# A four-layer graph network on one Trainium2 core: PSUM banks of the neighbour stage, vectors spread by TensorE, and a new order

## The chip, the cores and the metric

The kernel runs on 1 core of one Trainium2 chip. The metric is the time of one execution in device microseconds (us). Before the change it is 1116.02 us (median of three runs, 1114.41 to 1116.51).

## What is computed

64 graphs of 128 nodes with 256 features go through four layers, each with a residual and a layer norm. All weights and the adjacency are shared by the graphs. Cut to what matters:

```python
x = layernorm(x + gat0(x))        # Wh = x W; e = leaky(s_i + d_j); mask; softmax; softmax(e) Wh
x = layernorm(x + gat1(x))        # the same with 128 columns, output [att h, h]
x = layernorm(x + conv(x))        # deg * (x Wi' + b) + adj (x Wj')
x = layernorm(x + gat3(x))        # four heads, elu, output head, elu, then
                                  # y = relu(o w1 + b1) w2 + b2 + o, layernorm(y) * gamma + beta
```

In every attention layer two vectors, a source and a destination, turn the projected features into the two scores of a node. The kernel multiplies them into the weights first (`W a`), so that a projection yields the scores as extra columns.

## The kernel before

The graphs are taken in 32 units of two (`G = 2`). A unit passes through four stages: **a** (the first attention layer: `a_project`, `a_scores`, `a_turn`, `a_mix`), **b** (the second, and the convolution: `b_transpose`, `b_project`, `b_scores`, `b_turn`, `b_mix`, `b_convolve`, `b_conv_project`), **c** (the four heads: `c_transpose`, six thirds of `c_project`, `c_scores`, `c_turn`, `c_mix`) and **d** (the output head and the feed-forward part: `d_project`, `d_scores`, `d_turn`, `d_mix`, `d_ff1`, `d_ff2`). Matrix products in full precision are made of a high part and a low part of either operand, three products each: ScalarE (ACT) casts the high part (`high`, `_h`), VectorE (DVE) or GpSimd (POOL) subtracts to get the low part (`low`, `_l`). POOL also computes the reciprocal root of each norm's variance (`variance_eps` and `rstd`, L422 and L428), and DVE applies the norm (L1397).

The order of the work is written out by hand. Each engine has a function `turn(u)` that lists its steps; `u.main(8, d_ff1)` says that in turn t the engine does `d_ff1` of unit t - 8. `early` holds for units 0 to 3, `main` for 4 to 27, `late` for 28 to 31, and `at` for all. An engine runs its queue strictly in this order, and semaphores make it wait for the other engines, so a step that waits holds up all that is listed behind it.

PSUM has eight banks, two for each stage (`bank_a0` to `bank_d1`, L139). A step that writes a bank waits until the last reader of its earlier contents is done. In the kernel before, each stage uses its own pair:

- `a_scores` writes `bank_a0`, `a_turn` `bank_a1`, `a_mix` `bank_a0`; `a_project` fills both and waits for the norm of the unit before (L706).
- `b_conv_project` writes `bank_b1`, where the third norm's input is summed too; `b_project` writes the same bank and waits for that norm (`norm2.done`, L739).
- `c_transpose` writes `bank_c0` and waits for the heads of the unit before (L786); the six thirds of `c_project` all write `bank_c1` (L801).
- `d_ff1`, `d_ff2` and the second half of `d_project` share `bank_d1`; `d_project` waits for the last norm's sum (L849).

`c_mix` of heads 0 and 1 (L828) waits until ACT has copied both blocks of turned weights from PSUM (`p_t`, L1108). `d_ff2` (L887) waits until ACT has applied relu (L1140) and cast its high part (L1146) and POOL has made the low part (L505).

At the start ACT's queue issues four broadcast loads of vectors to all 128 partitions (L1340 to L1344); SP's queue loads W0, the adjacency and the first unit, and later a broadcast of the head vectors (L361) and of the output head's (L367). DVE's `attend` (L1559) multiplies a broadcast vector into a weight. `high_l0` (L1154) casts W0 after its score columns are made; then DVE makes its low part (L1770), and `a_project` waits for that (L703).

Of the kernel before, what the change touches and what calls it, by code (L numbers as in the profile page):

```python
# [6 lines left out]
G = 2  # L7
# [24 lines left out]
VECTORS = 4  # L32
ADJ_DEG, ADJ_MADE = 6, 7
# [4 lines left out]
FILLS = G * THIRDS  # L38

# [42 lines left out]
LAST_LAG = 11  # L82
# [8 lines left out]
def build(nc, x, x_t, adj, adj_t, w0, a0_src, a0_dst, w1, a1, w2_t, b2, wh, ah, wo, ao,  # L91
          ff1, fb1_t, ff2, fb2, gamma, beta, out):
    ctx = ExitStack()
    with ctx:
# [25 lines left out]
        fb1_c = sb("fb1_c", [P, DC])  # L120

# [48 lines left out]
        class Norm:  # L170


            def __init__(self, name, y=None, on_act=False):
                self.on_act = on_act
                self.raises = 3 if on_act else 2
# [29 lines left out]
        att0 = Attention("att0", SLOPE_L0, bank_a0, bank_a1[:, 0:G * P], bank_a1, proj0, D)  # L205
# [12 lines left out]
        norm1, norm2 = Norm("norm1", bank_b0), Norm("norm2", bank_b1)  # L218
# [32 lines left out]
        norm3, norm4 = Norm("norm3", bank_d1), Norm("norm4", on_act=True)  # L251
# [7 lines left out]
        ah_bc = flat(proj3)[:, 0:2 * H * D].rearrange("p (h k f) -> p h k f", h=H, k=2)  # L259
        ao_bc = flat(elu3)[:, 0:2 * D].rearrange("p (k f) -> p k f", k=2)  # L260
        junk = elu4[:, :].rearrange("p (k f) -> p k f", k=2)
        a0_bc = flat(o_s).rearrange("p (k f) -> p k f", k=2)
        a1_bc = flat(relu_s)[:, 0:2 * F1].rearrange("p (k f) -> p k f", k=2)
        b2_bc = flat(norm4.y)[:, 0:D]
# [4 lines left out]
        a0_in, a1_in, ah_in, ao_in = (sem(f"a{k}_in") for k in "01ho")  # L269
        b2_in = sem("b2_in")  # L270
# [50 lines left out]
        def _(sp):  # L321
# [12 lines left out]
            sp.dma_start(adj_i[:, :], adj[:, :]).then_inc(adj_in, 16)  # L334
            load_xt(0)
            sp.dma_start(adj_ti[:, :], adj_t[:, :]).then_inc(adj_t_in, 16)
# [21 lines left out]
            def load_head_vectors(s):  # L358
                if s.again:
                    return  # L360
                sp.dma_start(ah_bc.rearrange("p h k f -> p (h k f)"), over_rows(ah.rearrange("h f -> (h f)")))\  # L361
                    .then_inc(ah_in, 16)

            def load_out(s):
                if s.again:
                    return
                sp.dma_start(ao_bc.rearrange("p k f -> p (k f)"), over_rows(ao)).then_inc(ao_in, 16)  # L367
                sp.dma_start(wo_s, wo.rearrange("(c p) f -> p c f", p=P)).then_inc(wo_in, 16)
# [24 lines left out]
            def turn(u):  # L393
                u.late(2, load_next_xt)
                u.at(2, load_heads)
                u.at(2, load_head_vectors)
                u.at(0, load_ff)
                u.at(3, load_l2)
                u.main(9, store)
                u.late(3, load_next)  # L400
                u.early(1, load_next_xt)
                u.late(11, store)
                u.at(3, load_vectors)
                u.at(3, load_out)
# [10 lines left out]
        def _(pool):  # L415
# [143 lines left out]
            def turn(u):  # L559
                u.early(3, variance_eps, norm0)  # L560
                u.early(3, rstd, norm0)
                u.early(4, variance_eps, norm1)
                u.early(4, rstd, norm1)
                u.late(6, c_head_low, 3)
                u.late(7, variance_eps, norm3)
                u.late(7, rstd, norm3)
                u.late(3, rstd, norm0)
# [438 lines left out]
        def _(act):  # L1006
# [147 lines left out]
            def high_l0(s):  # L1154
                if s.again:
                    return
# [641 lines left out]
```

## Time and profile before

| | us |
|---|---|
| median of three runs | 1116.02 |
| lowest and highest run | 1114.41 and 1116.51 |
| the profiled execution | 1116.94 |
| its span, first to last instruction | 1115.1 |
| TensorE (PE) busy in it | 1033.9 (93%) |
| ACT, DVE, POOL busy | 839.3, 748.3, 748.1 |

The profiled execution took 1116.94 us, of which 1115.1 lie between the first and the last instruction and 1.84 around them. The mean granted TensorE clock is 0.981 of full speed. The page cuts the span in 40 slices: PE is busy 90% or more in all but the first three and the last three of them. So the span has three parts: the fill, until the pipeline is full; a long middle in which one unit leaves each turn; and the drain.

### The profile page before, as it was taken

The numbers are of one execution on the slowest core, as the hardware profiler recorded it, in microseconds if no ns is written. First come the engines' busy times: TensorE is split into PE (matmuls) and PEld (weight loads), VectorE is DVE, ScalarE is ACT, GpSimd is POOL, SyncE is SP. The second block draws the span as 40 slices with busy tenths as digits, with TensorE's granted clock in tenths as the row PEclk, the third lists the DMA queues.
The fourth block names the chain that finished last, engine by engine and source line by source line (L and its number), as shares of the span: only waits on it lengthen the run. The fifth ranks groups of instructions, "written<-read, shape, count | busy, mean of one in ns | idle before, by whom it ended". The sixth has DMA issues, their size and how long they took to land.

```text
span 1115.1 us, 24156 instructions
## 1 busy us (share of the span) xinstructions
PE 1033.9 (93%) x7936; PEld 988.3 (89%) x7936; DVE 748.3 (67%) x3192; ACT 839.3 (75%) x2539; POOL 748.1 (67%) x1010
## 2 busy tenths in 40 slices
PE   2679999999999999999999999999999999999863
PEld 2578999999999999999999999999999999999862
DVE  3776776667777766677777766777777666776531
ACT  2467787887877778878777788787777887777652
POOL 2465778667677776676777766766777766677652
PEclk9889999999999999999999999999999999999995
DMA  6200000001001100000000110000000000000000
GB/s 198 81 20 20 20 30 29 21 20 30 10 30 29 30 29 30 20 29 11 30 30 29 30 30 20 29 11 30 30 29 30 30 19 21 21 11 11 11 10 19
DMA packets 40413, 32.61 MB, mean 29 GB/s; under 512 B 2528, under 2 KB 40032, under 8 KB 40160
## 3 DMA queue, kind: packets, MB, share of 16 engines
q1 hardware_dynamic: 39712, 30.55, 8.7%
q8 instruction: 63, 1.03, 0.4%
q10 hardware_dynamic: 576, 0.52, 0.2%
q14 instruction: 62, 0.51, 0.1%
HBM read 22.68 MB, written 8.39 MB: 28 GB/s over the span
## 4 chain that ended last, share of the span: by engine, by line
PE 82%; ACT 6%; POOL 6%; DVE 4%; issue 2%; DMA 1%; SPq 0%; ACTq 0%; DVEq 0%; POOLq 0%
PE bank_c L680 25%; PE bank_d L856 16%; PE bank_b L680 14%; PE bank_d L680 10%; PE bank_a L680 7%; PE bank_c L811 3%; ACT p_t L1108 1%; PE bank_c L673 1%; PE bank_d L896 1%; PE bank_c L824 1%; ACT elu L1131 1%; POOL h_l L489 1%; PE bank_b L697 1%; POOL elu L510 1%; POOL o_l L500 1%
## 5 line engine op out<-in xcount | busy, mean ns | idle before, releaser
L1088 ACT COPY proj<-bank_c 128x344 f32<-128x344 f32 x192 | 86.5, 450 | 127.7 <-PE bank_c L680 127.5
L489 POOL TENSOR_TENSOR h_l<-h_s,h_h 128x512 fp32r<-128x512 f32 x128 | 161.5, 1292 | 5.1 <-ACT h_h L1120 5.1
L680 PE MATMUL bank_c<-p_t,proj 128*128 128x128 f32 x1024 | 139.2, 281 | 12.3 <-ACT p_t L1108 10.5
L680 PEld LDWEIGHTS bank_c<-p_t,proj 128*128 128x128 f32 x1024 | 124.0, 191 | 23.6 <-ACT p_t L1108 16.5
L1512 DVE SCALAR_TENSOR_TENSOR h_s<-elu,bank_c 128x512 f32<-128x512 f32 x128 | 87.8, 686 | 63.8 <-POOL elu L510 63.8
L483 POOL TENSOR_TENSOR p<-p,rsum 128x512 f32<-128x512 f32 x64 | 66.7, 1042 | 92.9 <-DVE rsum L1505 92.9
L428 POOL TENSOR_TENSOR norm_rstd<-norm_var_eps,half_c 128x2 f32<-128x2 f32 x160 | 110.4, 696 | 6.3
L856 PE MATMUL bank_d<-wo_h,h_l 128*128 128x258 f32 x512 | 106.2, 289 | 1.0 <-DVE norm_y L1547 0.9
L510 POOL TENSOR_SCALAR elu<-elu 128x512 f32<-128x512 f32 x128 | 79.5, 622 | 35.7 <-ACT elu L1113 35.5
L856 PE MATMUL bank_d<-wo_l,h_h 128*128 128x258 f32 x512 | 102.7, 282 | 0.0
L856 PE MATMUL bank_d<-wo_h,h_h 128*128 128x258 f32 x512 | 102.6, 282 | 0.0
L680 PE MATMUL bank_c<-wh_h,xt_l 128*128 128x344 f32 x384 | 100.7, 343 | 0.4 <-ACT proj L1088 0.3
L1102 ACT ACTIVATE p<-z,neg_max 128x128 f32<-128x128 f32 x256 | 100.0, 401 | 0.3 <-DVE neg_max L1500 0.3
L1353 DVE CUSTOM_DVE_ANT_0 z<-bank_c,mask 128x128 f32<-128x128 f32 x256 | 65.9, 314 | 50.5 <-PE bank_c L811 50.4
L456 POOL TENSOR_TENSOR x_l<-x,x_h 128x512 fp32r<-128x512 f32 x32 | 41.5, 1297 | 82.0 <-ACT x_h L1067 81.9
L680 PE MATMUL bank_c<-wh_h,xt_h 128*128 128x344 f32 x384 | 92.0, 321 | 0.0
L680 PE MATMUL bank_c<-wh_l,xt_h 128*128 128x344 f32 x384 | 91.8, 320 | 0.0
L1113 ACT ACTIVATE elu<-bank_c 128x512 f32<-128x512 f32 x128 | 76.9, 601 | 19.1 <-PE bank_c L680 17.5
L856 PEld LDWEIGHTS bank_d<-wo_h,h_l 128*128 128x128 f32 x512 | 80.9, 189 | 4.4 <-DVE norm_y L1547 1.2
L1094 ACT ACTIVATE z<-z,proj 128x128 f32<-128x128 f32 x256 | 82.0, 393 | 1.7 <-DVE bank_c L1353 1.7
L856 PEld LDWEIGHTS bank_d<-wo_l,h_h 128*128 128x128 f32 x512 | 79.4, 189 | 0.0
L856 PEld LDWEIGHTS bank_d<-wo_h,h_h 128*128 128x128 f32 x512 | 79.3, 189 | 0.0
(181 smaller groups left out, 3291.8 us busy)
## 6 DMA issues: line engine op xcount, KB each, us to landing
xt_s<-x_t_in_dram SPq DMA_DIRECT2D x64, 128.0 KB, 2.3
x<-x_in_dram SPq DMA_DIRECT2D x32, 256.0 KB, 2.7
out_dram<-result SPq DMA_DIRECT2D x32, 256.0 KB, 2.4
wh_stage<-wh_in_dram SPq DMA_DIRECT2D x4, 256.0 KB, 3.7
proj<-ah_in_dram SPq DMA_DIRECT2D x1, 1024.0 KB, 7.4
h_s<-wo_in_dram SPq DMA_DIRECT2D x1, 1024.0 KB, 7.2
p_t<-ff_in_dram SPq DMA_DIRECT2D x2, 256.0 KB, 7.0
p<-w_t_in_dram SPq DMA_DIRECT2D x1, 512.0 KB, 4.4
```

Source lines behind the costliest of these rows:

```text
L428: pool.tensor_tensor(norm.rstd[:, :], norm.var_eps[:, :], half_c[:, :], ALU.pow)\
L483: pool.tensor_tensor(p3[:, b, :, :], p3[:, b, :, :], rsum3[:, b, :].unsqueeze(2).to_broadcast([P, H, P]), ALU.mult)\
L489: pool.tensor_tensor(h_l[:, h, :, :, :], h_s[:, h, :, :, :], h_h[:, h, :, :, :].bitcast(F32), ALU.subtract).then_inc(h_lo, 1)
L510: pool.tensor_scalar(elu3[:, h % 2, :], elu3[:, h % 2, :], 1.0, -1.0, ALU.mult, ALU.add)\
L680: last = nc.tensor.matmul(dst, left, right, start=(k == 0), stop=(k == len(pairs) - 1 and not open_end))
L856: last = nc.tensor.matmul((bank_d0, bank_d1)[b][:, 0:D + 2], left, right, start=(h == 0 and k == 0), stop=(h == H - 1 and k == 3 * DC - 1))
L1088: nc.scalar.copy(proj3[:, b, third * FILL:(third + 1) * FILL], bank_c1[:, 0:FILL]).then_inc(head_proj_kept, 1)
L1094: last = nc.scalar.activation(z3[:, b, h, :], z3[:, b, h, :], ACT.Prelu, bias=proj3[:, b, h:h + 1], alpha=SLOPE_L3)
L1102: last = nc.scalar.activation(p3[:, b, h, :], z3[:, b, h, :], ACT.Exp, bias=neg_max3[:, b, h:h + 1], accum_out=sum3[:, b, h:h + 1])
L1113: nc.scalar.activation(elu3[:, h % 2, :], (bank_c0, bank_c1)[h % 2][:, :], ACT.Exp)\
L1353: return nc.vector.tensor_tensor_reduce(z, d, mask[:, :], 1.0, LOWEST, ALU.add, ALU.max, top)
L1512: nc.vector.scalar_tensor_tensor(h_s[:, h, :, :, :].rearrange("p c b n -> p (c b n)"), elu3[:, h % 2, :], 0.0, (bank_c0, bank_c1)[h % 2][: ...
```

## The change

The change does four things.

1. It moves PSUM work into the other banks of the neighbouring stage. `a_scores` goes to `bank_a1`, so that all of the first attention's scores and weights stand there; ACT's `lean` then waits until DVE is through with that bank (`maxing * 3` in place of `* 3 - 2`). `b_conv_project` and the third norm's sum go to `bank_a1`, `d_ff2` and the feed-forward sum to `bank_a0`, `c_transpose` to `bank_d1`, the first third of `c_project` to `bank_c0`. With them go the waits: `b_project` no longer waits for `norm2.done`, but the second half of `a_project` does; `a_mix` waits for `norm4.summed`, `d_ff2` for `proj0_kept`, `c_transpose` for `relu_made`.
2. The vectors come as one row of 1536 floats and one row of 2048 floats, each on one partition (two loads on ACT's queue). TensorE multiplies a column of ones with 512 columns of such a row, which spreads them over 128 partitions into a bank that is idle at the time: seven such matmuls, three ahead of the first `a_project`. The adjacency's two loads move from SP's queue to ACT's.
3. W0 is cast without its score columns as soon as it has landed; the columns follow in a cast and a subtraction of their own.
4. The five tables of turns are written anew. One unit now passes stage a in one turn less.

The core of the diff:

```diff
-        att0 = Attention("att0", SLOPE_L0, bank_a0, bank_a1[:, 0:G * P], bank_a1, proj0, D)
+        att0 = Attention("att0", SLOPE_L0, bank_a1, bank_a1[:, 0:G * P], bank_a1, proj0, D, shared=True)
...
-        norm1, norm2 = Norm("norm1", bank_b0), Norm("norm2", bank_b1)
+        norm1, norm2 = Norm("norm1", bank_b0), Norm("norm2", bank_a1)
...
-        norm3, norm4 = Norm("norm3", bank_d1), Norm("norm4", on_act=True)
+        norm3, norm4 = Norm("norm3", bank_a0), Norm("norm4", on_act=True)
...
+            def spread_row(dst, k, row, arrived):
+                pe.wait_ge(arrived, 16)
+                nc.tensor.matmul(dst, ones[k:k + 1, :], row, start=True, stop=True).then_inc(spread, 1)
...
             def a_project(s):
                 if not s.again:
-                    pe.wait_ge(w0_lo, 1)
+                    pe.wait_ge(w0_lo, 2)
                 pe.wait_ge(lo0, s.n)
-                if s.again:
-                    pe.wait_ge(norm0.done, s.before)
                 for b, dst in enumerate((bank_a0, bank_a1)):
+                    if s.again and b == 0:
+                        pe.wait_ge(norm0.done, s.before)
+                    if s.before > CONV_AFTER_A and b == 1:
+                        pe.wait_ge(norm2.done, s.before - CONV_AFTER_A)
...
             def a_mix(s):
+                if s.n > OUT_AFTER_A:
+                    pe.wait_ge(norm4.summed, s.n - OUT_AFTER_A)
                 pe.wait_ge(att0.kept, s.n)
...
             def b_project(s):
...
+                if s.again:
+                    pe.wait_ge(conv_lo, s.before * G - 1)
                 pe.wait_ge(xt1_kept, s.n)
-                if s.again:
-                    pe.wait_ge(norm2.done, s.before)
...
-                last = product(bank_b1[:, b * D:(b + 1) * D],
+                if b == 0:
+                    pe.wait_ge(att0.kept, min(s.n + CONV_AFTER_A, UNITS))
+                last = product(bank_a1[:, b * D:(b + 1) * D],
...
             def c_transpose(s):
+                if s.third:
+                    pe.wait_ge(relu_made, s.two_before)
+                elif not s.again:
+                    pe.wait_ge(attended, WH_COLUMNS)
                 pe.wait_ge(norm2.done, s.n)
-                if s.again:
-                    pe.wait_ge(h_made, s.before * H - 1)
-                transpose_x(x3, bank_c0).then_inc(xt3, 1)
+                transpose_x(x3, bank_d1).then_inc(xt3, 1)
...
-                elif s.again:
-                    pe.wait_ge(norm4.summed, s.before)
+                else:
+                    pe.wait_ge(lo3, min(s.n + 1, UNITS))
...
             def d_ff2(s):
 
+                pe.wait_ge(proj0_kept, min(s.n + OUT_AFTER_A, UNITS))
                 pe.wait_ge(relu_lo, s.n)
...
-                act.wait_ge(att.maxing, s.n * 3 - 2)
+                act.wait_ge(att.maxing, s.n * 3 if att.shared else s.n * 3 - 2)
...
             def high_l0(s):
                 if s.again:
                     return
+                act.wait_ge(w0_in, 16)
+                nc.scalar.copy(w0_h[:, :, 0:D], w0_s[:, :, 0:D]).then_inc(w0_hi, 1)
+
+            def high_l0_columns(s):
+                if s.again:
+                    return
                 act.wait_ge(attended, W0_COLUMNS)
-                nc.scalar.copy(w0_h[:, :, :], w0_s[:, :, :]).then_inc(w0_hi, 1)
+                nc.scalar.copy(w0_h[:, :, D:D + 2], w0_s[:, :, D:D + 2]).then_inc(w0_hi, 1)
...
+            act.dma_start(vector_row, vectors.rearrange("(a n) -> a n", a=1)).then_inc(vectors_in, 16)
+            act.dma_start(ah_row, ah.rearrange("h f -> (h f)").rearrange("(a n) -> a n", a=1)).then_inc(ah_in, 16)
+            act.dma_start(adj_i[:, :], adj[:, :]).then_inc(adj_in, 16)
+            act.dma_start(adj_ti[:, :], adj_t[:, :]).then_inc(adj_t_in, 16)
```

Three places show what the new tables move. The first is PE in a middle turn, from the turned weights of stage c to the feed-forward part (`p3` are the weights, `p3_t` the turned ones; L824 is `c_turn`, the products of `p3_t` are `c_mix`, those of `w1_s` `b_project`). Before:

```order
L824 MATMUL bank_c0<-ident,p3 128x128 x4
L680 MATMUL bank_d0<-att4_p_t,proj4 128x128 x4
L824 MATMUL bank_c1<-ident,p3 128x128 x4
L673 MATMUL bank_b0<-ident,x1 128x128 x4
L680 MATMUL bank_c0<-p3_t,proj3 128x128 x4
L680 MATMUL bank_b1<-w1_s,xt1_s 128x130 x4
L680 MATMUL bank_c1<-p3_t,proj3 128x128 x4
```

and in the changed kernel:

```order
L675 MATMUL bank_b0<-ident,x1 128x128 x4
L853 MATMUL bank_c0<-ident,p3 128x128 x4
L682 MATMUL bank_d0<-att4_p_t,proj4 128x128 x4
L853 MATMUL bank_c1<-ident,p3 128x128 x4
L682 MATMUL bank_b1<-w1_s,xt1_s 128x130 x4
L682 MATMUL bank_c0<-p3_t,proj3 128x128 x4
L682 MATMUL bank_c1<-p3_t,proj3 128x128 x4
L694 MATMUL bank_b0<-ident,proj1 128x128 x2
L682 MATMUL bank_a0<-w0_h,xt0_l 128x258 x2
```

`b_project` moved between the second `c_turn` and the first `c_mix`, and `a_project` now follows `b_scores` in the same turn, ahead of `d_ff1`.

The second place is PE behind `d_ff1`, up to the first product of `d_ff2` (`relu_l`). Before:

```order
L680 MATMUL bank_c0<-p3_t,proj3 128x128 x4
L680 MATMUL bank_c1<-p3_t,proj3 128x128 x4
L680 MATMUL bank_a0<-proj0,att0_p_t 128x256 x2
L697 MATMUL bank_b0<-ident,att1_p 128x128 x2
L673 MATMUL bank_c0<-ident,x3 128x128 x4
L680 MATMUL bank_d1<-ff2_h,relu_l 128x256 x2
```

and in the changed kernel:

```order
L682 MATMUL bank_c0<-p3_t,proj3 128x128 x4
L694 MATMUL bank_a1<-ident,proj0 128x128 x2
L682 MATMUL bank_c1<-p3_t,proj3 128x128 x4
L675 MATMUL bank_d1<-ident,x3 128x128 x4
L699 MATMUL bank_b0<-ident,att1_p 128x128 x2
L682 MATMUL bank_a0<-ff2_h,relu_l 128x256 x2
```

`a_mix` (L680 with `proj0`) went elsewhere, and `a_scores` (L694 with `proj0`) came into its place.

The third place is POOL in a middle turn (L515 or L516 is `d_elu_less`, which waits for `d_mix` and ACT). Before:

```order
L422 TENSOR_TENSOR norm2_var_eps<-norm2_moments,eps_c 128x2
L428 TENSOR_TENSOR norm2_rstd<-norm2_var_eps,half_c 128x2
L515 TENSOR_SCALAR elu4<-elu4 128x512
L441 TENSOR_TENSOR xt0_l<-xt0_s,xt0_h 128x512
L500 TENSOR_TENSOR o_l<-o_s,o_h 128x512
```

and in the changed kernel:

```order
L516 TENSOR_SCALAR elu4<-elu4 128x512
L422 TENSOR_TENSOR norm4_shift<-zero_c,norm4_moments 128x2
L423 TENSOR_TENSOR norm4_var_eps<-norm4_moments,eps_c 128x2
L423 TENSOR_TENSOR norm2_var_eps<-norm2_moments,eps_c 128x2
L429 TENSOR_TENSOR norm2_rstd<-norm2_var_eps,half_c 128x2
L501 TENSOR_TENSOR o_l<-o_s,o_h 128x512
```

The third norm's root (`norm2_rstd`) stood ahead of `d_elu_less` and now stands behind it.

## Rows read from the trace of the kernel before

**Rows 1.** The windows of fill, middle and drain: stretch, length, busy time by engine, clock.
```profile
0.00:117.21 117.21, 79.73 (x487) 70.92 (x487) 68.38 (x312) 63.71 (x186) 57.16 (x72) 0.93 0.26 77
117.21:979.33 862.12, 851.96 (x6699) 821.63 (x6698) 613.25 (x2624) 695.84 (x2131) 614.50 (x836) 1.00 0.08 25
979.33:1115.10 135.77, 102.23 (x757) 95.76 (x755) 66.72 (x256) 79.74 (x224) 76.40 (x104) 0.91 0.04 13
```
**Rows 2.** PE's waits in the fill: line waited for, us in total, times, longest.
```profile
PE bank_a L680 <- DVE x L1397: 10.5, 3, 4.4
PE bank_b L680 <- DVE x L1397: 3.9, 1, 3.9
```
**Rows 3.** PE's waits in the middle, the largest.
```profile
PE bank_c L680 <- ACT p_t L1108: 7.5, 26, 0.3
```
**Rows 4.** PE's waits in the drain, the two whose semaphores the change replaces.
```profile
PE bank_c L673 <- DVE h_s L1512: 1.3, 1, 1.3
PE bank_d L856 <- DVE norm_y L1547: 0.9, 1, 0.9
```
**Rows 5.** Timeline of the start: start, duration, engine, line, operation, [idle before, releaser].
```profile
7.61 0.42 DVE L1559 SCALAR_TENSOR_TENSOR elu<-w_s,o_s 128x256 f32<-128x256 f32 x1 [0.91 <-DMA o_s<-a_dst_in_dram]
...
9.12 0.62 ACT L1158 CAST w_h<-w_s 128x516 fp32r<-128x516 f32 x1 [5.12 <-DVE elu L1559]
...
10.51 0.62 ACT L1040 CAST xt_h<-xt_s 128x512 fp32r<-128x512 f32 x1 [0.78 <-DMA xt_s<-x_t_in_dram]
...
11.21 1.34 POOL L441 TENSOR_TENSOR xt_l<-xt_s,xt_h 128x512 fp32r<-128x512 f32 x1 [9.65 <-ACT xt_h L1040]
...
12.70 0.77 PE L680 MATMUL bank_a<-w_h,xt_l 128*128 128x258 f32 x2 [12.70 <-POOL xt_l L441]
```
**Rows 6.** DMA issues: transfer, queue, count, size, median us from issue to landing.
```profile
x<-x_in_dram SPq DMA_DIRECT2D x32, 256.0 KB, 2.7
...
w_s<-w_in_dram SPq DMA_DIRECT2D x1, 256.0 KB, 5.0
```
**Rows 7.** PE's timeline in the fill: `a_mix` and the first third of `c_project`, unit 0.
```profile
20.01 2.08 PE L680 MATMUL bank_a<-proj,att_p_t 128*128 128x256 f32 x4 [0.46 <-ACT att_p_t L1025]
...
62.95 0.56 PE L680 MATMUL bank_c<-wh_h,xt_l 128*128 128x344 f32 x2
```
**Rows 8.** DVE and ACT of unit 0's first attention: `lean` and the last step of `maxing`.
```profile
17.36 0.60 ACT L1011 ACTIVATE bank_a<-bank_a,proj 128x128 f32<-128x128 f32 x2 [1.33 <-DVE bank_a L1353]
...
17.62 0.16 DVE L1373 SCALAR_TENSOR_TENSOR att_neg_max<-bank_a,att_neg 128x2 f32<-128x2 f32 x1
```
**Rows 9.** PE's timeline in one turn of the middle.
```profile
497.03 1.16 PE L680 MATMUL bank_c<-p_t,proj 128*128 128x128 f32 x8 [0.29 <-ACT p_t L1108]
498.03 1.06 PE L680 MATMUL bank_b<-w_s,xt_s 128*128 128x130 f32 x8
...
501.67 2.13 PE L680 MATMUL bank_c<-p_t,proj 128*128 128x128 f32 x16
503.64 1.03 PE L680 MATMUL bank_a<-proj,att_p_t 128*128 128x256 f32 x4
...
505.36 0.50 PE L680 MATMUL bank_d<-ff_h,relu_l 128*128 128x256 f32 x2
```
**Rows 10.** The relu chain of that turn, ACT and POOL, same columns.
```profile
501.87 0.84 ACT L1140 ACTIVATE relu_s<-bank_d,fb_c 128x256 f32<-128x256 f32 x2 [0.48 <-PE bank_d L680]
...
503.26 0.61 ACT L1146 CAST relu_h<-relu_s 128x512 fp32r<-128x512 f32 x1
...
504.03 1.28 POOL L505 TENSOR_TENSOR relu_l<-relu_s,relu_h 128x512 fp32r<-128x512 f32 x1
```
**Rows 11.** The third norm in that turn, POOL and DVE, with `d_elu_less` behind it.
```profile
495.59 0.70 POOL L428 TENSOR_TENSOR norm_rstd<-norm_var_eps,half_c 128x2 f32<-128x2 f32 x1
...
496.42 1.00 DVE L1397 TENSOR_SCALAR x<-bank_b,norm_moments,norm_rstd 128x256 f32<-128x256 f32 x2 [1.25 <-POOL norm_rstd L428]
...
496.59 0.62 POOL L515 TENSOR_SCALAR elu<-elu 128x512 f32<-128x512 f32 x1 [0.30 <-ACT elu L1131]
```

More of the change, by code:

```diff
@@ L32 @@
 VECTORS = 4
+ROW, ROWS = 1536, 7
 ADJ_DEG, ADJ_MADE = 6, 7
@@ L995, in turn @@
[L995 to L1001 removed]
+                u.late(6, d_scores)
+                u.main(5, c_scores, 1)
+                u.main(4, b_convolve, 0)
+                u.early(4, b_convolve, 1)
+                u.main(5, c_project, 3)
+                u.main(4, b_convolve, 1)
+                u.late(4, b_convolve, 1)
@@ new lines, in turn @@
+                u.at(3, b_project)
+                u.at(5, c_mix, 0)
+                u.main(5, c_mix, 1)
+                u.main(3, b_scores)
+                u.early(5, c_mix, 1)
+                u.late(3, b_scores)
+                u.early(3, b_scores)
+                u.at(3, spread_head, 3)
+                u.late(5, c_mix, 1)
+                u.early(2, a_project)
+                u.main(2, a_project)
+                u.early(6, d_ff1)
+                u.late(2, a_project)
+                u.main(6, d_ff1)
@@ new lines, in turn @@
+                u.late(2, a_scores)
+                u.main(5, c_mix, 2)
+                u.late(6, d_ff1)
+                u.main(2, a_scores)
+                u.main(5, c_mix, 3)
+                u.late(5, c_mix, 2)
+                u.late(4, c_transpose)
+                u.early(5, c_mix, 2)
+                u.main(4, c_transpose)
+                u.early(4, c_transpose)
+                u.late(5, c_mix, 3)
+                u.early(5, c_mix, 3)
+                u.at(3, b_turn)
+                u.main(6, d_ff2)
@@ new lines, in turn @@
+                u.early(2, a_scores)
+                u.late(6, d_ff2)
+                u.early(6, d_ff2)
+                u.late(3, b_mix)
+                u.early(3, b_mix)
+                u.at(0, spread_head, 0)
+                u.main(3, b_mix)
+                u.main(4, c_project, 0)
+                u.late(4, c_project, 0)
+                u.late(2, a_turn)
+                u.early(4, c_project, 0)
+                u.at(4, c_project, 1)
+                u.main(4, c_scores, 0)
+                u.late(4, c_scores, 0)
@@ new lines, in turn @@
+                u.main(2, a_turn)
+                u.early(4, c_scores, 0)
+                u.at(5, d_project, 0)
+                u.at(3, spread_out)
+                u.early(2, a_turn)
+                u.early(4, c_project, 2)
+                u.early(5, d_project, 1)
+                u.late(4, c_project, 2)
+                u.late(4, c_scores, 1)
+                u.early(4, c_scores, 1)
+                u.main(5, d_project, 1)
+                u.main(2, a_mix)
+                u.late(5, d_project, 1)
@@ new lines, in turn @@
+                u.late(1, top, att0)
+                u.main(1, top, att0)
+                u.early(2, neg_max, att1)
+            dve.wait_ge(w0_hi, 1)
+            nc.vector.tensor_tensor(w0_l[:, :, 0:D], w0_s[:, :, 0:D], w0_h[:, :, 0:D].bitcast(F32), ALU.subtract)\
+                .then_inc(w0_lo, 1)
+            dve.wait_ge(spread, 1)
+            for c in range(DC):
+                for k in range(2):
+                    attend(w0_s[:, c, 0:D], a0_bc[:, k, :], w0_s[:, c, D + k:D + k + 1])
```

965 lines of the change are left out of this document (453 added, 512 removed).

## The prediction

> **What bounds the kernel now.** I read the windows first [rows 1]. In the middle, from the first `d_ff1` at 117.21 us to the 28th at 979.33, PE is busy 851.96 of 862.12 us at a granted clock of 1.00: 27 turns of 31.9 us with some 10 us of idle in all. There no order can win more than those 10 us. The fill has 37.5 us without PE (117.21 - 79.73) and the drain 33.5 (135.77 - 102.23). The waits of PE by stretch say what ends this idle time. In the fill the largest, after the very first one, are for the norm of the unit before, 10.5 us in three waits of `a_project` and 3.9 us in one of `b_project` [rows 2]: the bank rings a and b. In the middle one wait stands out, `c_mix` for the copied weights, 7.5 us in 26 waits [rows 3]. In the drain most idle time is the chain of the last unit through its own steps, which no bank moves; two waits are on semaphores that the change replaces, 1.3 and 0.9 us [rows 4]. So the change can gain in three places, and lose wherever a chain beside PE in the middle grows past PE's own work.
>
> The sum is made on the profiled execution: 1116.94 us, 1.84 outside the span, and 0.92 above the median of the runs shown. About 0.2%, 2.2 us, is what a measurement of this kernel can tell from no change.
>
> **The start.** Today the score columns of W0 wait for the second broadcast vector until 7.61, ACT casts W0 at 9.12, the first unit lands just ahead of 10.51, and cast, low part and first matmul follow to 12.70 [rows 5]. Now the vectors are rows of 6 and 8 KB instead of broadcasts, and on ACT's queue the cast of unit 0 stands behind the cast of W0's columns. I take it step by step from the landing of W0, with durations of [rows 5]: cast 0.62, a low part that I put at 0.7, four `attend`s from 7.61 to just ahead of 9.12 = 1.4, a cast of the columns that I put at 0.3, cast of the unit 0.62, low part 1.34, and 0.5 for five hand-overs: 5.5 us. W0 was issued at 0.7. It lands 5.0 us later if nothing changes and 2.7 if the queues are as quiet as for x later [rows 6], so the first matmul comes at 11.2 or 8.9. I take 10.3, since 512 KB of broadcasts are gone but all other loads still run beside it: **-2.4 us** (-1.5 to -3.8). The unit's own landing could still be the later one; then nothing is won here. The three spreads ahead of `a_project` run while PE is idle.
>
> **The fill behind it.** From the first matmul to the first `c_project` of unit 0 today are 62.95 - 12.70 = 50.25 us [rows 5, 7]. On that way unit 0 stands behind one of the three waits of `a_project`, unit 2's, and behind the 3.9 us wait of `b_project` of unit 1 [rows 2]. In the new order `a_project` of unit 2 comes behind unit 0's convolution, and `b_project` no longer waits for `norm2.done`. I follow unit 0 through the new queue with the same durations and reach `c_project` 46.5 us after the first matmul: **-3.7**. Behind that I take **-1.5** to the first `d_ff1`, less than the other waits of [rows 2], since a chain of a single unit stays as long as it is. Against it stand two costs, which are in the 46.5. Four spreads lie behind the first `a_project`. Two passes of 512 columns are as many columns as the four matmuls of `a_mix` with 256, which take 2.08 us in the fill and 1.03 in the middle [rows 7, 9]; so they are 4 to 8 us of PE's work, most of it where PE is idle now. And `lean` of the first attention, which starts at 17.36, now waits for `neg_max`, 17.62 + 0.16 [rows 8]: 0.4 us for each unit's chain in the fill, hidden in the middle.
>
> A rule speaks against the shared bank. The row shows that ACT and the tail of `maxing` overlap today, with the scores and `top` in different banks [rows 8]. The Trainium skill, PSUM — Partial Sum Buffer, PSUM bank collisions raise a hardware error, says that two engines must not touch one bank at a time, whatever the addresses. By it the wait can't be had for less than these 0.4 us; without it the sum would be 0.4 lower. The trace can't show a collision, only the overlap in separate banks.
>
> The matmuls of `a_mix` take twice as long at 20.01 as at 503.64 [rows 7, 9]; the granted clock of the fill is 0.93 on average, between the two levels of 1.2 and 2.4 GHz [rows 1]. The Trainium skill, TensorE: Matmul & The Clock Gate, The HAM clock gate, says that the slow level is the default and activity releases it. By it the spreads just ahead of `a_project` might release it early, and with `a_mix` at 1.03 the sum would be 1 us lower; I don't count on that.
>
> Fill: -2.4 - 3.7 - 1.5 = **-7.6** (from -3, if the unit's landing or the spreads eat the half, to -13, if all of [rows 2] goes).
>
> **The middle.** The wait of `c_mix` for the second copy is 0.29 us a turn [rows 9], 7.5 in all [rows 3]. `b_project`, eight matmuls of about 0.9 us [rows 9], now stands between the second `c_turn` and `c_mix`, and covers the copy: **-7.5**. What is late next? Behind `d_ff1` stood two heads of `c_mix`, `a_mix`, two transposes, then `d_ff2`: 501.67 to 505.36 = 3.69 us [rows 9]. The relu chain ends at 504.03 + 1.28 = 505.31 [rows 10]: not a recorded wait, but no slack either. Now `a_mix` (1.03) is gone from there, and `a_scores`, two matmuls of 128 columns (by sixteen in 1.97 [rows 9], 0.25), stands in its place: PE arrives 2.9 us after `d_ff1`. The chain gets shorter too, as `relu_h` follows relu at once: 0.2 hand-over + 0.84 + 0.61 + 0.16 + 1.28 + 0.05 = 3.1 to 3.2 [rows 10]. So `d_ff2` waits 0.2 to 0.3 us a turn, if POOL is free in time; `h_l` of head 0 (1.28 like `relu_l`) now stands just ahead of `relu_l`. I take 0.25 in 24 turns: **+6** (0 to +8, should `h_l` push it). The norm of the unit before costs nothing by my count (rival D). Middle: **-1.5** (-7.5 to +8).
>
> **The drain** has the same last four turns. `c_transpose` no longer waits for the heads, nor `d_project` for the last norm: **-2.2** (-4 to 0) [rows 4].
>
> **Sum:** 1116.94 - 7.6 - 1.5 - 2.2 = 1105.6 for an execution like the profiled one, 1104.7 for the median.
>
> **Rivals.**
> **B, no new wait in the middle.** The relu chain hides after all. For it: PE idles 0.3 us a turn today, and the chain needs only 0.3 less. Against it: the chain has no slack now. Time: 1104.7 - 6 = 1098.7.
> **C, the start and the fill don't move.** The vectors come off the path but the unit's own transfer is what PE waits for (the cast at 10.51 is released by it [rows 5]), and the spreads and the rings that now cross stages hold the fill as the old ones did. For it: a unit's chain through its stage is as long as before. Then the fill gives 0: 1104.7 + 7.6 = 1112.3, up to 1117 if the relu wait is at its upper end.
> **D, slower.** The second half of `a_project` waits in every turn for the third norm. Today POOL makes that norm's root at 495.59, ahead of `d_elu_less` at 496.59, and DVE applies it by 497.4 [rows 11]. Now the root stands behind `d_elu_less`, which starts some 0.9 us after `d_mix` ends (ACT's exponential of as many elements, 0.6, and two hand-overs): 0.9 + 0.62 + two variances that I put at 0.2 + 0.70 + 0.1 + 1.00 = 3.7 us after `d_mix`. In that time PE has `b_project` (0.9), two heads of `c_mix` (1.97) and, in `c_turn`, `b_scores` and half of `a_project`, twelve more matmuls, at 1.97 / 16 each 1.5: 4.4 us [rows 9]. The slack is 0.7, by estimate. Each 0.1 us beyond it costs 2.7 us in 27 turns, and 0.42 us beyond it eats the whole gain of 11.3. With 0.6 (a chain 1.3 us longer than I count), from a late `d_elu_less` or another step of POOL, it gives 1104.7 + 16.2 = 1120.9. Against it is only that slack.
>
> **How the numbers follow.** My forecast has a chance of 0.52, its own range is 1098 to 1111. B has 0.16, C 0.15, D 0.17. Faster by over 0.2% (under 1113.8) are the forecast, B and half of C: 0.76. The rest of C and a little of D lie within 0.2%: 0.09. Slower is the rest of D: 0.15. The range, 1094 to 1117, takes in the forecast, C and nearly all of B (down to a fill of -12 beside it), and leaves out D and the tail of B.
>
> **What would show it.** Right: first matmul at 10 to 11 us; first `d_ff1` near 109.6; no wait of `c_mix` for `p_t` in the middle, and 0.2 to 0.3 us a turn of `d_ff2` for `relu_l` in its place; the middle at 861 us for 27 turns; the two drain waits gone. Wrong: a wait of `a_project` for the norm's DVE step in every turn (D), a first matmul still released by the unit's landing at 12.7 (C), or a middle under 856 us (B).

## The result, and the profile after

The changed kernel takes 1087.10 us (median of four runs, 1086.55 to 1087.60), the kernel before beside it 1115.60 (1114.41 to 1116.51): a ratio of 0.9743, with a 95% interval of 0.9727 to 0.9758. The gain is 28.5 us; 11.3 were forecast, and 1087.1 lies below the range of 1094 to 1117.

The profiled execution took 1087.44 us, with a span of 1085.6. Its first `d_ff1` starts at 106.91 and the 28th at 953.82, so these are the windows of fill, middle and drain, as in [rows 1]:

```profile
0.00:106.91 106.91, 88.31 (x496) 71.82 (x497) 66.38 (x311) 61.31 (x179) 55.45 (x73) 1.00 0.22 66
106.91:953.82 846.91, 839.20 (x6699) 823.72 (x6697) 627.36 (x2622) 703.62 (x2133) 618.63 (x836) 1.00 0.09 26
953.82:1085.60 131.78, 102.77 (x760) 96.67 (x758) 67.52 (x262) 80.53 (x229) 75.61 (x104) 0.89 0.04 13
```

| | before | after | measured | forecast |
|---|---|---|---|---|
| fill | 117.21 | 106.91 | -10.3 | -7.6 |
| middle, 27 turns | 862.12 | 846.91 | **-15.2** | **-1.5** |
| drain | 135.77 | 131.78 | -4.0 | -2.2 |

The middle has 13.7 of the 18.2 us by which the sum missed (1105.6 against 1087.4), the fill 2.7, the drain 1.8. What the forecast said of the middle is there all the same: the wait of `c_mix` [rows 3] is gone from PE's waits, and `d_ff2` waits for `relu_l` in its place, 24 times 0.29 us:

```profile
PE bank_a L682 <- POOL relu_l L506: 7.0, 24, 0.3
PE bank_c L682 <- DVE h_s L1544: 0.7, 3, 0.2
```

By this view the middle won 1.4 us (7.5 + 1.1 + 0.5 before, 7.0 + 0.7 after), which is the forecast. But PE's *busy* time fell too, from 851.96 to 839.20 us, with the same 6699 matmuls and a granted clock of 1.00 in both. The same question put to PE's weight loads (PEld) gives another answer. Before, in the middle, its waits are (line waited for, us in total, times, longest):

```profile
PEld bank_c L680 <- ACT p_t L1108: 13.7, 26, 0.5
PEld bank_b L697 <- ACT att_p L1019: 8.2, 24, 0.4
PEld bank_c L680 <- DVE h_s L1512: 2.3, 8, 0.4
PEld bank_c L824 <- POOL p L483: 1.3, 1, 1.3
```

and after:

```profile
PEld bank_a L682 <- issue: 12.0, 24, 0.5
PEld bank_c L682 <- DVE h_s L1544: 1.4, 3, 0.5
```

("issue" is the wait for `relu_l`: the 24 waits of PE above, seen from its weight loads.) The wait that PE's rows put at 7.5 us is 13.7 here, and one that PE's rows don't have at all, `b_turn` for ACT's exponentials, is 8.2. The four rows of before sum to 25.5, the two of after to 13.4: 12.1 of the 15.2 us. With the small rows that are left (2.4 before, 0.2 after) it is 14.3.

The timeline shows why. `a_mix` and the step behind it, PE's weight loads before:

```profile
503.86 0.41 PEld L680 LDWEIGHTS bank_a<-proj,att_p_t 128*128 128x128 f32 x2
504.63 0.20 PEld L697 LDWEIGHTS bank_b<-ident,att_p 128*128 128x128 f32 x2 [0.36 <-ACT att_p L1019]
```

The load for `b_turn` stands still for 0.36 us. PE's own row of `a_mix` starts at 503.64 and lasts 1.03 [rows 9], to 504.67: the modelled end of the matmul ahead covers the wait, and the time counts as busy. After, with a step behind it that need not wait, the row still says 1.02, and the next step starts 0.67 us after it:

```profile
498.31 1.02 PE L682 MATMUL bank_a<-proj,att_p_t 128*128 128x256 f32 x4
498.98 0.67 PE L682 MATMUL bank_c<-wh_h,xt_l 128*128 128x344 f32 x2
499.49 0.48 PE L682 MATMUL bank_c<-wh_l,xt_h 128*128 128x344 f32 x2
```

Of the 0.32 us between the two pitches (0.99 and 0.67) only a part is the wait. Behind `a_mix` this step of `c_project` takes 0.51 us to the next row, 498.98 to 499.49; behind the convolution's matmuls it takes 0.32, 501.02 to 501.34. So 0.2 us of `a_mix` only moved into the row behind it. Its pitch where nothing waits is 0.87, as `before_a_mix_early` shows below.

And `d_ff2` after, with its weight load: 0.29 us of idle by PE, 0.50 by PEld.

```profile
487.60 0.30 PEld L682 LDWEIGHTS bank_a<-ff_h,relu_l 128*128 128x128 f32 x2 [0.50 <-issue]
487.63 0.48 PE L682 MATMUL bank_a<-ff_h,relu_l 128*128 128x256 f32 x2 [0.29 <-POOL relu_l L506]
```

The start came earlier than forecast, as W0 landed 2.8 us after its issue, not 5.0 [rows 6]; the four later spreads take 2.07 us each:

```profile
3.71 0.62 ACT L1190 CAST w_h<-w_s 128x512 fp32r<-128x512 f32 x1
...
8.66 0.77 PE L682 MATMUL bank_a<-w_h,xt_l 128*128 128x258 f32 x2 [2.29 <-POOL xt_l L442]
...
16.47 2.08 PE L682 MATMUL bank_a<-proj,att_p_t 128*128 128x256 f32 x4 [0.52 <-ACT att_p_t L1054]
18.48 2.07 PE L705 MATMUL bank_c<-proj,ones 1*128 1x512 f32 x2
...
23.86 2.07 PE L705 MATMUL bank_d<-proj,ones 1*128 1x512 f32 x2
...
58.53 0.56 PE L682 MATMUL bank_c<-wh_h,xt_l 128*128 128x344 f32 x2
```

### The profile page after: what moved, and what is told of

Same layout as the page of the kernel before. It is cut to its first block, busy times and chain, and to the rows that moved or that the text cites. A ratio compares the mean times of both kernels' runs of the same rounds, so it can differ in the third digit from the quotient of the medians.

```text
span 1085.6 us, 24279 instructions
## 1 busy us (share of the span) xinstructions
PE 1030.3 (95%) x7950; PEld 992.2 (91%) x7950; DVE 761.3 (70%) x3193; ACT 845.5 (78%) x2540; POOL 749.7 (69%) x1011
## 3 DMA queue, kind: packets, MB, share of 16 engines
q8 instruction: 63, 1.03, 0.4%
## 4 chain that ended last, share of the span: by engine, by line
PE 65%; POOL 13%; ACT 12%; issue 5%; DVE 5%; ACTq 0%; DVEq 0%; POOLq 0%
PE bank_c L682 17%; PE bank_d L885 17%; PE bank_a L682 14%; PE bank_b L682 6%; POOL relu_l L506 3%; PE bank_d L682 3%; POOL p L484 3%; PE bank_c L840 3%; ACT relu_s L1172 2%; ACT z L1126 2%; DVE x L1429 2%; ACT relu_h L1178 2%; ACT att_p L1048 1%; POOL norm_rstd L429 1%; PE bank_a L926 1%
## 5 line engine op out<-in xcount | busy, mean ns | idle before, releaser
L682 PE MATMUL bank_c<-p_t,proj 128*128 128x128 f32 x1024 | 133.3, 278 | 2.3 <-ACT p_t L1140 1.6
L1544 DVE SCALAR_TENSOR_TENSOR h_s<-elu,bank_c 128x512 f32<-128x512 f32 x128 | 85.3, 685 | 48.8 <-POOL elu L511 48.7
L682 PE MATMUL bank_c<-wh_h,xt_l 128*128 128x344 f32 x384 | 103.7, 351 | 0.3 <-ACT proj L1120 0.3
L1152 ACT CAST h_h<-h_s 128x512 fp32r<-128x512 f32 x128 | 81.8, 642 | 4.5 <-DVE h_s L1544 4.0
L495 POOL TENSOR_TENSOR att_p<-att_p,att_rsum 128x256 f32<-128x256 f32 x32 | 19.6, 613 | 92.0 <-DVE att_rsum L1410 92.0
L1429 DVE TENSOR_SCALAR x<-bank_a,norm_moments,norm_rstd 128x256 f32<-128x256 f32 x128 | 63.7, 540 | 21.1 <-POOL norm_rstd L429 21.1
L1145 ACT ACTIVATE elu<-bank_c 128x512 f32<-128x512 f32 x128 | 73.7, 601 | 3.3 <-PE bank_c L682 2.9
```

Source lines behind the costliest of these rows:

```text
L682: last = nc.tensor.matmul(dst, left, right, start=(k == 0), stop=(k == len(pairs) - 1 and not open_end))
L1145: nc.scalar.activation(elu3[:, h % 2, :], (bank_c0, bank_c1)[h % 2][:, :], ACT.Exp)\
L1152: nc.scalar.copy(h_h[:, h, :, :, :], h_s[:, h, :, :, :]).then_inc(h_hi, 1)
L1429: last = nc.vector.tensor_scalar(dst[:, b, :], norm.y[:, b, :], norm.moments[:, b, 0:1], norm.rstd[:, b:b + 1], ALU.subtract, ALU.mult)
L1544: nc.vector.scalar_tensor_tensor(h_s[:, h, :, :, :].rearrange("p c b n -> p (c b n)"), elu3[:, h % 2, :], 0.0, (bank_c0, bank_c1)[h % 2][: ...
```

## The experiments

Two readings stand against each other. **M**, masked waits: a short wait of PE lies under the modelled end of the matmul ahead; its price is the growth of the pitch, from one step's start to the next, and the weight loads show it. **R**: the wait view has the whole price, and the rest was won by matmuls that run faster in the new banks. Other runs ask where the fill's gain is from, what the bank moves are worth, and how near rival D was. All ratios are to the kernel before, run on the same chip; the changed kernel has 0.9743, and 0.001 is 1.1 us.

| run | median us | ratio, 95% interval |
|---|---|---|
| `undo_mix_order` | 1111.70 | 0.9948 (0.9931 to 0.9964) |
| `relu_halves` | 1081.53 | 0.9682 (0.9660 to 0.9704) |
| `exp2_only` | 1086.45 | 0.9720 (0.9700 to 0.9740) |
| `halves_exp2` | 1073.53 | 0.9619 (0.9604 to 0.9633) |
| `before_a_mix_early` | 1116.73 | 0.9999 (0.9987 to 1.0011) |
| `norm2_late` | 1097.70 | 0.9832 (0.9811 to 0.9853) |
| `conv_bank_b1` | 1262.35 | 1.1312 (1.1289 to 1.1334) |
| `undo_vectors` | 1087.69 | 0.9737 (0.9709 to 0.9766) |
| `undo_cast` | 1085.86 | 0.9725 (0.9700 to 0.9749) |
| `undo_both` | 1087.18 | 0.9729 (0.9706 to 0.9752) |
| `first_rows_only` | 1085.87 | 0.9732 (0.9717 to 0.9746) |
| `best` | 1071.32 | 0.9589 (0.9567 to 0.9611) |

**`undo_mix_order`.** In the changed kernel, the order around `c_mix` as before.

```diff
 # PE
-                u.main(3, b_transpose)
...
                 u.main(5, c_turn, 1)
+                u.main(3, b_transpose)
...
-                u.at(3, b_project)
                 u.at(5, c_mix, 0)
+                u.main(3, b_project)
 # ACT
-                u.main(3, b_keep_x)
...
                 u.main(5, c_keep_weights, 1)
+                u.main(3, b_keep_x)
```

> The changed kernel, with one place of PE's order in the middle turns set back to that of the kernel before: b_transpose behind the second c_turn, b_project behind the first head of c_mix (and ACT's copy of xt1 behind the second copy of p_t, as it was). Theory M (masked waits: a short wait of PE lies under the tail of the matmul ahead of it, so the row of the wait shows only a part of its price; the price is the growth of the pitch from one step's start to the next): before, b_transpose took 0.92 us a turn from its start to c_mix where it takes 0.43 to 0.44 without a wait, and c_mix some 0.1 more; so 0.5 to 0.56 us in 24 turns come back, +12 to +13.5 us, 1099 to 1101, while the wait view shows only some 0.29 a turn (7 us). Rival R (the wait view has the whole price, and what the middle won beyond it came from matmuls that run faster in the new banks): +7 us, 1094.

The ratio rose by 0.0205, 23 us; the middle is 869.50 us, 22.6 longer. PE's waits show 7.0 more; the weight loads show 12.6, as M says, and a second new wait, of `c_turn` for the weights `p`, which M's expectation had not seen: `b_transpose` had stood ahead of `c_turn` and covered it. PE's rows, then PEld's:

```profile
PE bank_a L682 <- POOL relu_l L506: 7.1, 24, 0.3
PE bank_c L682 <- ACT p_t L1142: 7.0, 24, 0.3
```

```profile
PEld bank_c L682 <- ACT p_t L1142: 12.6, 24, 0.5
PEld bank_a L682 <- issue: 12.1, 24, 0.5
PEld bank_c L853 <- POOL p L484: 6.5, 24, 0.4
```

12.6 + 6.5 = 19.1 of 22.6 us. R's 7 is far off, and so is M's own forecast of 12 to 13.5, by the second wait. The banks are those of the changed kernel, and still PE's busy time in the middle grew from 839.20 to 853.02 us: what grew there is no speed of a bank.

**`relu_halves`.** POOL makes `relu_l` in two steps, one for each graph; each half of `d_ff2` waits for its own.

```diff
-                pool.tensor_tensor(relu_l[:, :, :], relu_s[:, :, :], relu_h[:, :, :].bitcast(F32), ALU.subtract)\
-                    .then_inc(relu_lo, 1)
+                for b in range(G):
+                    rows = slice(b * P, (b + 1) * P)
+                    pool.tensor_tensor(relu_l[:, :, rows], relu_s[:, :, rows], relu_h[:, :, rows].bitcast(F32),
+                                       ALU.subtract).then_inc(relu_lo, 1)
...
-                pe.wait_ge(relu_lo, s.n)
                 for b in range(G):
+                    pe.wait_ge(relu_lo, s.n * G - (G - 1 - b))
```

> The changed kernel; POOL makes the low part of relu in two steps, one for each graph, and d_ff2's first half waits for the first alone. It takes away the wait of d_ff2 that the trace of the changed kernel shows, 0.29 us a turn, 7.0 us in 24. Theory M: the pitch from b_turn to d_ff2 is 0.73 us with the wait and 0.2 to 0.31 where a turn of weights stands without one; 0.42 us or a little more in 24 to 28 turns, -10 to -12 us, 1075 to 1077. Rival R: -7 us, 1080. If another wait takes its place (b_turn for ACT's exponentials), less than 4 us.

It won 0.0061, 7 us: short of M's size. The wait is gone, but the weight loads show the one that took its place, behind `b_mix`:

```profile
PEld bank_c L684 <- issue: 5.2, 24, 0.2
PEld bank_c L684 <- DVE h_s L1546: 1.4, 3, 0.5
```

There `c_project` waits for the third head's elu, which frees `bank_c0`: the elu ends at 6.57 us after the start of `d_ff1`, `c_project` starts at 6.72. PE's rows put 1.3 us of idle there in all. By its size alone this run can't tell M from R; the next two do.

**`halves_exp2`** and **`exp2_only`.** ACT's exponential of the third head goes ahead of the cast of xt3, with the halves and without them.

```diff
+                u.main(5, c_elu_exp, 2)
                 u.at(4, c_high)
...
-                u.main(5, c_elu_exp, 2)
```

> The changed kernel with relu's low part in halves, and ACT's exponential of the third head ahead of its cast of xt3 in the middle turns. With the halves alone the wait of d_ff2 was gone (b_turn's pitch fell by 13.1 us in 27 turns, 7.0 of it shown as idle), but 8.5 us came back in b_mix's pitch: c_project waits there, nearly unseen, for the third head's elu, which ends 0.15 us ahead of it. Theory M: that chain gets 0.17 us shorter or more; -3 to -6 us from 1081.5, 1076 to 1079. Rival R: no row shows that wait, so the time stays at 1081.5, within 1 us.

> The changed kernel with only the second of the two edits of halves_exp2: ACT's exponential of the third head ahead of the cast of xt3. Theory: with relu's low part in one piece d_ff2 is late by 0.5 us, and the third head's elu is ready when b_mix is done, so nothing waits for it: 1087, within 1 us. Rival: the 8 us between relu_halves (1081.5) and halves_exp2 (1073.5) are worth of this edit alone: 1079.

Together 0.9619, 0.0063 or 7 us under the halves, a bit more than M expected. The edit alone gives 0.9720, whose interval overlaps that of the changed kernel. So a wait that PE's view hardly has was worth 7 us, once the one ahead of it was gone, and nothing before that.

**`before_a_mix_early`.** In the kernel before, `a_mix` ahead of the fourth head of `c_mix`.

```diff
+                u.main(4, a_mix)
                 u.at(7, c_mix, 3)
...
-                u.main(4, a_mix)
                 u.main(5, b_turn)
```

> The kernel before, with a_mix of the middle turns put between the third and the fourth head of c_mix instead of behind the fourth; no bank and no other step changes. In the kernel before a_mix takes 0.97 us from its start to the next step (26.3 us in 27 turns), in the changed kernel 0.68 (18.3 us). Theory M: its matmuls were as fast before, and 0.3 us of the 0.97 is a wait of the step behind it (b_turn for ACT's exponentials) that no row shows as idle. Then a_mix falls to 0.68 here, the fourth head of c_mix, which now stands ahead of b_turn, takes some 0.3 us more, and the time stays within 2 us of the kernel before. Rival R: the bank or the shared bank makes the matmul slower; then a_mix keeps 0.97 wherever it stands, and the fourth head its 0.89 to 1.0.

The time is the same. `a_mix` moved from 0.97 to 0.87, not to 0.68. Behind it nothing waits here: the fourth head's loads follow those of `a_mix` by 0.03 us (PEld's rows below). So 0.87 is what `a_mix` takes, and 0.1 us of its 0.97 was a wait, not 0.3. What stands ahead of `b_turn` took over its wait: the fourth head, 0.89 us where nothing waits (484.45 to 485.34 after), has a pitch of 1.20, of which 0.15 us show as idle. From the third head to `b_turn` it is 2.96 us in both orders: 501.67 to 504.63 before, 500.37 to 503.33 here.

```profile
501.26 1.03 PE L680 MATMUL bank_a<-proj,att_p_t 128*128 128x256 f32 x4
502.13 1.05 PE L680 MATMUL bank_c<-p_t,proj 128*128 128x128 f32 x8
503.33 0.44 PE L697 MATMUL bank_b<-ident,att_p 128*128 128x128 f32 x2
```

```profile
501.15 0.73 PEld L680 LDWEIGHTS bank_a<-proj,att_p_t 128*128 128x128 f32 x4
501.91 1.08 PEld L680 LDWEIGHTS bank_c<-p_t,proj 128*128 128x128 f32 x8
503.33 0.20 PEld L697 LDWEIGHTS bank_b<-ident,att_p 128*128 128x128 f32 x2 [0.34 <-ACT att_p L1019]
```

A pitch that depends on what stands behind a step, in the same bank, is no speed of a matmul; but this run has M's size only in part.

**`norm2_late`.** One more step of POOL, 0.62 us on a tile that nothing else uses, ahead of the third norm's variance.

```diff
+                u.main(3, spare_step)
                 u.main(3, variance_eps, norm2)
```

> The changed kernel with one more step of POOL in the middle turns, 0.62 us on a tile of its own, between d_elu_less and the third norm's variance. It moves the chain of rival D later by 0.62 us: the third norm, for which the second half of a_project waits, and o_l behind it. By the trace of the changed kernel the norm is applied at 482.00 and the weight load of that second half starts at 482.18, a hand-over later, so the slack is under 0.2 us: a new wait of 0.45 to 0.6 us in 24 turns, +11 to +14 us, 1098 to 1101, shown by the weight-load engine's waits and nearly not by PE's. Rival (the slack of 0.7 us that was counted before the result): nothing, 1087 within 1 us.

0.0089 more, 10 us; the middle is 857.58 us, 10.7 longer. The wait of rival D appears, 4.5 us by PE and 8.9 by PEld:

```profile
PE bank_a L690 <- DVE x L1437: 4.5, 21, 0.5
```

```profile
PEld bank_a L690 <- DVE x L1437: 8.9, 21, 0.8
```

**`conv_bank_b1`.** The convolution's product and the third norm's sum in `bank_b1`, with the old waits, in the new order.

```diff
-        norm1, norm2 = Norm("norm1", bank_b0), Norm("norm2", bank_a1)
+        norm1, norm2 = Norm("norm1", bank_b0), Norm("norm2", bank_b1)
...
-                    if s.before > CONV_AFTER_A and b == 1:
-                        pe.wait_ge(norm2.done, s.before - CONV_AFTER_A)
...
-                    pe.wait_ge(conv_lo, s.before * G - 1)
+                    pe.wait_ge(norm2.done, s.before)
...
-                if b == 0:
-                    pe.wait_ge(att0.kept, min(s.n + CONV_AFTER_A, UNITS))
-                last = product(bank_a1[:, b * D:(b + 1) * D],
+                last = product(bank_b1[:, b * D:(b + 1) * D],
```

> The changed kernel with the convolution's product and the third norm's sum in bank_b1 again (b_project waits for the norm of the unit before, a_project's second half no longer does); the order stays. Theory: the order is only possible with the other bank. b_project starts 0.43 us after d_mix's end, the norm is done some 3.9 us after it: 3.4 to 3.6 us more in each of 27 turns and more, 1180 to 1195. Rival: the bank moves are worth little by themselves and the order has the gain: under 1100.

This order can't do without this bank; an order made for the old bank was not tried, and the other bank moves were not undone. The price is far above the expected one: 37.55 us a turn, 6.2 more than after, of which the wait is 3.5 (439.82 to 443.74, from the second `c_turn` to `b_project`, is 3.92, against 0.44 after). PE's largest wait from 115 us on, one turn as a window, and `b_project` behind the wait:

```profile
PE bank_b L682 <- DVE x L1425: 75.4, 23, 3.7
```

```profile
400.00:437.55 37.55, 33.94 (x250) 33.16 (x249) 23.25 (x98) 26.03 (x80) 22.92 (x32) 0.91 0.08 22
```

```profile
443.74 2.10 PE L682 MATMUL bank_b<-w_s,xt_s 128*128 128x130 f32 x8 [3.32 <-DVE x L1425]
```

The granted clock is 0.91 in such a turn, and 1.00 in the middle of the changed kernel; from 443.74 to 449.05, the three steps behind the wait, it is 0.50. `b_project` takes 2.10 us behind the wait and 1.06 in [rows 9], the pace of the lower level, 1.2 of 2.4 GHz; the three steps behind the wait take 2.7 us more by their pitch (`b_project` 1.0, `c_mix` 1.5, `b_scores` 0.15). The Trainium skill, TensorE: Matmul & The Clock Gate, The HAM clock gate, says that an idle array falls back to the lower level; the trace agrees, with a clock of 0.50 behind 3.3 us of idle time.

**The start.** `undo_vectors` loads broadcasts again, without spreads, and with the adjacency on SP's queue. `undo_cast` casts W0 in one piece. `undo_both` does both. `first_rows_only` keeps the row and the spreads of the first three vectors, and broadcasts the others.

```diff
 # undo_vectors
-        a0_bc = bank_b0[:, :].rearrange("p (k f) -> p k f", k=2)
+        a0_bc = flat(o_s).rearrange("p (k f) -> p k f", k=2)
...
+            act.dma_start(a0_bc[:, 0, :], over_rows(vectors[0:256])).then_inc(a0_in, 16)
...
 # undo_cast
-                act.wait_ge(w0_in, 16)
-                nc.scalar.copy(w0_h[:, :, 0:D], w0_s[:, :, 0:D]).then_inc(w0_hi, 1)
+                act.wait_ge(attended, W0_COLUMNS)
+                nc.scalar.copy(w0_h[:, :, :], w0_s[:, :, :]).then_inc(w0_hi, 1)
...
 # first_rows_only
-                u.at(3, spread_head, 1)
-                u.at(3, spread_head, 2)
-                u.at(3, spread_head, 3)
-                u.at(3, spread_out)
```

> The changed kernel with the vectors as four broadcasts on ACT's queue and two on SP's again, the adjacency on SP's queue, and no spreads; banks, order and the early cast of W0 stay. Theory S (the start came from the vectors and the emptier queues: W0 landed 2.8 us after its issue instead of 5.0): the first matmul goes from 8.66 back to 12 to 13, and the end moves by the same or a little less, since four spreads of 2 us leave the fill: +2 to +4 us, 1089 to 1091. Rival: the fill hides the start, or the spreads cost as much as the earlier start gives: within 1 us of 1087.

> The changed kernel with W0 cast and its low part made in one piece, after the score columns, as before; all else stays. Theory: with the vectors on the chip by 3.7 us the split is worth nothing, since the attends then begin 1.2 us earlier (no low part ahead of them) and ACT's cast of the unit stands behind the columns either way: first matmul at 8.1 to 8.9 instead of 8.66, time within 1 us of 1087. Rival: the cast ahead of the columns is what brings the start forward: first matmul +1.3 or more, +1 to +2 us.

> The changed kernel with both starts undone: vectors as broadcasts (and no spreads), and W0 cast in one piece after its columns. Banks and order stay, so this start is that of the kernel before, and the rest is not. Theory F (the fill was won by banks and order; the start counts one for one, and the later spreads had eaten it): first matmul at 12 to 13, first d_ff1 at 108 to 109, time 1088 to 1089.5. Rival: the early cast had kept the start of the broadcasts at 10.8 and is worth nothing else: first matmul at 10.8, 1087.5.

> The changed kernel with rows and spreads for the first three vectors only (two spreads ahead of the first a_project); the head vectors and the output head's come as broadcasts again, so that the five later uses of TensorE for them fall away. Theory S: the early start (first matmul at 8.7 instead of 10.8 with broadcasts alone) was given back by the later spreads, some 2 us each in the fill; then the first d_ff1 comes about 2 us earlier, near 105, and the time is about 1085. Rival: what holds the fill is a unit's own chain and the bank rings, not the start; then the first d_ff1 stays at 106 to 107 and the time at 1087.

| | first matmul | first `d_ff1` | 27 turns |
|---|---|---|---|
| before | 12.70 | 117.21 | 862.12 |
| after | 8.66 | 106.91 | 846.91 |
| `undo_vectors` | 10.81 | 107.08 | 846.16 |
| `undo_cast` | 8.99 | 106.16 | 846.11 |
| `undo_both` | 10.41 | 106.64 | 846.99 |
| `first_rows_only` | 8.52 | 105.17 | 846.21 |

The intervals of all four overlap that of the changed kernel: the vectors and the cast are worth nothing that these runs can tell. The profiles say a little more, one execution each: `undo_mix_order`, `exp2_only` and `norm2_late`, whose fill is that of the changed kernel, have the first matmul at 8.65 to 9.54 and the first `d_ff1` at 106.24 to 107.09, so a difference under 1 us says nothing. With broadcasts the first matmul is 2.15 us later and the first `d_ff1`, at 107.08, lies within that spread; with the early rows and without the later spreads that `d_ff1` comes at 105.17, and in `best`, which has the same rows, at 104.89. So the early start is real, and the later spreads give it back, as theory S had it for `first_rows_only`. For `undo_vectors` it missed (10.81, not 12 to 13, and no later end), and of `undo_both` theory F missed: its first matmul comes at 10.41, not at 12 to 13. The other 2.3 us come from the loads: before, the score columns waited for the second broadcast until 7.61 and the unit's cast for its landing until 10.51 [rows 5]; in `undo_both` these steps start at 6.28 and 8.31. Why the same loads landed sooner wasn't tried.

**`best`** joins `halves_exp2`, `first_rows_only` and `undo_cast`.

> The edits that won, together: relu's low part in halves, the third head's exponential ahead of the cast of xt3, rows and spreads for the first three vectors only, W0 cast in one piece. From 1073.5 by the single gains of 1.2 (first rows only against the changed kernel) and 0 to 1.2 (undone cast): 1071 to 1072.5. If the fill's gains don't add, 1073.5.

1071.32 us, 0.9589: 0.0154 or 17 us under the changed kernel, and faster than both kernels. From `halves_exp2` alone these runs don't tell it apart (the intervals overlap).

## Why the prediction was wrong

**The step that failed** is the first one, on the middle: "PE is busy 851.96 of 862.12 us [...] There no order can win more than those 10 us." PE's busy time was taken for work. It was work and masked waits: in the middle the weight loads are busy for about the same time in the six kernels below, all at a granted clock of 1.00 there, whatever the length.

| | 27 turns | PE busy | PEld busy | not PEld |
|---|---|---|---|---|
| before | 862.12 | 851.96 | 821.63 | 40.5 |
| after | 846.91 | 839.20 | 823.72 | 23.2 |
| `undo_mix_order` | 869.50 | 853.02 | 824.27 | 45.2 |
| `norm2_late` | 857.58 | 845.35 | 824.64 | 32.9 |
| `relu_halves` | 842.60 | 840.60 | 825.40 | 17.2 |
| `halves_exp2` | 834.24 | 833.54 | 822.63 | 11.6 |

The weight loads left 40.5 us open before, not 10. Not all of it is a wait, as a load can also stand still while a matmul really runs; but in `halves_exp2` 11.6 are left, and its middle is 27.9 us shorter than before.

**The terms of the middle.** The wait of `c_mix`: right as a mechanism, and its size off, -7.5 against 13.7 by the weight loads. The new wait of `d_ff2`: right in place and in arrival (`d_ff2` 3.15 us after `d_ff1`'s end forecast, 3.18 measured, 484.45 to 487.63), sized +6 against 12.0; PE was there after some 2.65 us (484.45 to 486.90, and 0.2 for `b_turn`), not 2.9, as the 3.69 us that the count began with held masked waits. The two errors cancel, -13.7 + 12.0 = -1.7 against -1.5, and that is luck. What had no term is the wait of `b_turn` for ACT's exponentials, which went with the new order behind `d_ff1`: 8.2 us by the weight loads. By pitch it comes to the same: the third head, the fourth and `a_mix` took 2.96 us before, and take 0.89 + 0.89 + 0.87 = 2.65 where nothing waits, 0.31 a turn or 8.4 us in 27. Rival B, no new wait, is refuted: the wait came, and the time is lower all the same. So the sign set for B, a middle under 856 us, came without B.

**The fill**: -10.3 against -7.6, within its bounds, with the parts wrong. The start won 4.0, not 2.4, as W0 landed at the quiet bound. From the first matmul to the first `c_project` are 49.9 us (8.66 to 58.53), not the 46.5 counted: the later spreads lie on unit 0's way and not all in idle time. Without spreads, in `undo_vectors`, it is 47.7 (10.81 to 58.49), so they have about 2 of the 3.4 us; the rest stays open. Behind that 5.9 were won, not 1.5 (54.26 before, 48.38 after). Banks and order together won most of the fill, as `undo_both` shows: 106.64, with a start at 10.41; no run parts the two. Rival C had half of that right, that the vectors would win nothing in the end, and not that the fill would stay.

**The drain**: -4.0 against -2.2, at its bound; both waits of [rows 4] are gone, and what won the other 1.8 is not shown.

**Rival D** did not come, but had far less than the 0.7 us of slack that were counted. The third norm is applied at 482.00, and the weight load that needs it starts at 482.18:

```profile
481.01 0.99 DVE L1429 TENSOR_SCALAR x<-bank_a,norm_moments,norm_rstd 128x256 f32<-128x256 f32 x2 [0.64 <-POOL norm_rstd L429]
...
482.18 0.31 PEld L682 LDWEIGHTS bank_a<-w_h,xt_l 128*128 128x128 f32 x2
```

`norm2_late` found 0.62 us to cost 10 us, so the slack is under 0.2. The norm took the 3.7 us counted, from the end of `d_mix`'s row (477.25 + 1.06 = 478.31). It was PE that came sooner, after 3.87 us and not 4.4: `c_turn` starts 0.17 us ahead of that modelled end, the load 0.12 us ahead of its matmul, and the 1.97 us taken for two heads held 0.1 of a masked wait (1.88 here, 479.48 to 481.36).

**The rules weighed.** The wait of `lean` for the whole of `maxing` left no mark in PE's waits of the middle. The spreads did not bring the higher clock to the first steps: `a_mix` of unit 0 takes 2.08 us, as before.

## What to carry to other kernels

Ask the weight loads, too, what TensorE waits for: a wait shorter than the modelled end of the matmul ahead counts as busy, and where PE showed 0.3 us, PEld showed 0.5. The wait of a load isn't its price either: behind `a_mix` it was 0.36 us, and the pitch had grown by 0.12 (0.99 against 0.87), as the rest lay under a matmul that really ran. Price a step that is moved by its pitch in a place where nothing behind it waits, together with that of the step behind it, and don't call TensorE full before its weight loads are. A wait that goes uncovers the next one: two edits that were worth 7 us and nothing alone gave 14 together.

## What the runs showed of the hardware

A wait of 3.3 us in every turn cost 6.2 us, as TensorE ran at half its pace, with a granted clock of 0.50, for three steps behind it. And the record of the granted clock does not always tell the pace: it reads 1.00 for the fill of the changed kernel, where `a_mix` takes 2.08 us at 16.47, twice its 1.02 in the middle.
